# A decoder layer on eight cores: four projection weights are rounded ahead of the copy of the last mixture instead of behind it

## The chip, the cores and the metric

The kernel runs on the 8 cores of one Trainium2 chip, in two dies of four (cores 0 to 3 and 4 to 7). Each core takes two of the 16 samples and computes the whole layer for them. There is no exchange between cores, but all of them read the same weights from HBM at about the same time. The metric is the device time in microseconds of the slowest core. Each core has five engines with queues of their own: PE (matrix products), DVE (vector operations), ACT (activations and copies), POOL (vector operations, slower) and SP, which here only issues DMA transfers. An engine works through its own queue in order, and semaphores are the only tie between queues.

## The reference, cut to what matters

The layer is self-attention, then an attention block that has a self part and a cross part over a context of 1500 rows, then a mixture of 16 experts. The change lies at the seam between the second and the third.

```python
# the attention block, for hidden states x (2 x 56 x 256 on a core) and the context
core = gqa(q, k, v)                     # 16 heads of 128
xout = gqa(qx, kx, vx)                  # 16 heads of 128, keys and values from the context
cat  = concatenate([core, xout])        # 4096 columns
catq = div_clamp_fp8(cat, proj_smooth)
x    = x + (catq @ wproj.T) * (proj_in_scale * proj_w_scale)
# then layer norm, gating over 16 experts, the best 4 mixed, added to x
```

`wproj.T` is 4096 by 256. It is float32, and since the matrix unit takes rounded operands (fp32r), a weight is split into a rounded upper part and the remainder, each of which is multiplied.

## The kernel before, in words

The part in question is `context_phase`. The 2 x 16 x 56 query rows of a core make 14 chunks of 128 rows. Each is scored against the 1500 context rows, put through a softmax, turned and split into `PT_hi` and `PT_lo`, and multiplied with the context (`mix`, L1432). Six groups of two or three chunks make six mixtures, numbered 0 to 5. A mixture ends in PSUM. ACT copies it to `c_UT` (`mixture`, L1274), PE multiplies it by the value weights (`project_out`, L1443; "out" below), and DVE scales and quantises the result into `xout` (`quantised_output`: L1374, then L104 to L108). The last mixture, number 5, feeds the last six heads.

The projection weights come in 16 pieces of 256 KB, called c = 0 to 15 here, two heads each. Every piece passes four stations:

- SP loads it into one of six buffers (`load_projection`, L1216; `stageT0` to `2` and `c_stage0` to `2`, so piece c uses buffer c mod 6). The load of a piece c from 6 on waits until the remainder of piece c-6 has been taken from the same buffer.
- ACT rounds it (`projection_hi`, L1286) into `cT_hi` (c = 0 to 4 and 15), `wk_hi` (5 to 8) or `PT_hi` (9 to 14).
- POOL takes the remainder of even pieces and DVE of odd ones (`projection_lo`, L1196), into `cT_lo`, `wk_lo` or `PT_lo`.
- PE multiplies (`project`, L1458 for the upper part, L1459 for the remainder), four matmuls for a piece, summed in one bank. Pieces 0 to 7 belong to the core heads. Pieces 13, 14 and 15 belong to the heads of the last group and wait until its quantising is done.

Behind piece 15 DVE adds the sum to `x` (L1395), and the expert phase begins: layer norm, transposes, gating, and a loop over 16 experts whose weights `w1` ACT, POOL and DVE split in the same manner (L128 and L135).

The order in each queue is written out by `context_order()`. Every step has a due time in units of one chunk, and the steps are sorted by it; each engine then takes its own steps from that list. `C_SPLIT` holds the due times of rounding (p_hi) and, 0.05 later, of the remainder (p_lo), as (count, first, last), spread evenly. The copy of mixture 5 is due at 13 + 1.9 + 1.58 = 16.48, its quantising at 17.12. `context_loads()` sorts the loads of SP in the same way, with `C_PROJECT_LOADS` for the pieces. A due time sets only the place in the queue, never a moment.

## Time and profile before

| what | us |
|---|---|
| runs of the kernel before | 401.93, 403.76, 404.19; median 403.76 |
| the profiled execution | 402.9 |
| its span on the slowest core, 0 | 401.1 |
| spans of cores 1 to 7 | 396.8, 396.3, 396.9, 398.8, 395.6, 396.0, 396.7 |
| PE, DVE, ACT, POOL busy on core 0 | 371.6, 245.6, 226.8, 141.7 |

The span runs from the first to the last instruction of a core. The profiled execution lasted 1.8 us longer than the span of its slowest core. Times within the span are counted from that core's first instruction. A busy PE is not the same as PE on the path: around the seam it is DVE and ACT that PE waits for.

### The profile page before, as it was taken

The page shows a single profiled execution, that of the slowest core. Times are in us where ns is not written, and L with a number is a line of the kernel's source. Part 1 is how long each engine was busy: PE and PEld are TensorE (multiplying, and loading weights), DVE is VectorE, ACT ScalarE, POOL GpSimd, SP SyncE. Part 2 cuts the span into 40 slices and gives each one's busy share as a digit, 9 for nine tenths or more (in the row PEclk, how much of TensorE's full clock was granted, in tenths as well). Part 3 has the DMA queues.
Part 4 walks back from the last instruction along what each step waited for, and adds up shares of the span by engine and source line. Part 5 has one row for each costly group of instructions (what it writes and reads, how often), then busy time and mean ns, then how long its engine had stood idle before and what let it go on. Part 6 is the DMA issues. An engine that isn't in the chain of part 4 may idle for free.

```text
span 401.1 us, 5894 instructions; the slowest of 8 cores (395.6 to 401.1 us)
## 1 busy us (share of the span) xinstructions
PE 371.6 (93%) x2009; PEld 299.1 (75%) x2009; DVE 245.6 (61%) x564; ACT 226.8 (57%) x452; POOL 141.7 (35%) x129
## 2 busy tenths in 40 slices
PE   4697999998999998988899999998999999889997
PEld 4355766886766775677679999997999988757775
DVE  1873746653684677872554465338336475799994
ACT  1253676543757776561878567356546664546642
POOL 2232458648356453571103021003110154534430
PEclk9599999999999999998999999999999999998999
DMA  6938171650564320016586514134452038999500
GB/s 128 320 91 210 61 232 31 187 180 0 126 156 139 132 98 6 12 68 146 129 204 171 148 45 149 45 77 117 116 137 99 26 107 249 333 302 337 180 1 13
DMA packets 21133, 53.21 MB, mean 133 GB/s; under 512 B 2816, under 2 KB 7888, under 8 KB 20976
## 3 DMA queue, kind: packets, MB, share of 16 engines
q1 hardware_dynamic: 20288, 51.53, 44.4%
q10 hardware_dynamic: 816, 1.30, 1.6%
q8 instruction: 17, 0.28, 0.3%
q14 instruction: 12, 0.10, 0.1%
HBM read 52.62 MB, written 0.21 MB: 132 GB/s over the span
## 4 chain that ended last, share of the span: by engine, by line
PE 65%; DVE 16%; DMA 6%; ACT 6%; issue 4%; POOL 2%; SPq 1%; DVEq 0%; POOLq 0%; ACTq 0%
PE banks L1432 15%; PE banks L222 11%; PE banks L1410 10%; PE banks L1679 4%; PE banks L1418 4%; PE banks L634 3%; PE banks L972 3%; PE banks L1693 3%; DMA a_b_raw<-attn_b_dram 2%; DMA w<-w_dram 2%; PE banks L669 2%; ACT c_P L1248 2%; DMA inv_dev<-deviation_rows 1%; DVE c_P L1349 1%; DVE kss L206 1%
## 5 line engine op out<-in xcount | busy, mean ns | idle before, releaser
L1364 DVE TENSOR_TENSOR PT_lo<-banks,PT_hi 125x512 fp32r<-125x512 f32 x42 | 27.7, 685 | 38.0 <-ACT PT_hi L1261 37.9
L1261 ACT ACTIVATE PT_hi<-banks 125x512 fp32r<-125x512 f32 x42 | 23.8, 596 | 37.9 <-PE banks L1418 37.9
L1432 PE MATMUL banks<-PT_hi,c_c_hi 125*128 125x256 f32 (+1 forms) x144 | 44.3, 308 | 0.2 <-issue 0.2
L1432 PE MATMUL banks<-PT_lo,c_c_hi 125*128 125x256 f32 (+1 forms) x144 | 43.3, 301 | 0.0
L1432 PE MATMUL banks<-PT_hi,c_c_lo 125*128 125x256 f32 (+1 forms) x144 | 43.3, 300 | 0.0
L1320 POOL TENSOR_TENSOR c_c_lo<-sq,c_c_hi 125x768 fp32r<-125x768 f32 x8 | 14.9, 1871 | 78.3 <-ACT c_c_hi L1294 78.3
L180 ACT ACTIVATE sq<-banks 125x512 f32<-125x512 f32 x48 | 28.8, 599 | 23.0 <-PE banks L222 22.8
L206 DVE TENSOR_REDUCE kss<-sq 125x4 f32<-125x512 f32 x48 | 32.4, 681 | 14.2 <-ACT sq L180 13.9
L198 POOL TENSOR_TENSOR krs<-kss,mhalf 125x16 f32<-125x16 f32 x12 | 35.4, 2948 | 1.0
L1410 PE MATMUL banks<-cT_hi,q_hi 128*128 128x500 f32 x84 | 35.0, 416 | 0.6 <-ACT rows L237 0.6
L1410 PE MATMUL banks<-cT_hi,q_lo 128*128 128x500 f32 x84 | 33.5, 399 | 0.0
L1410 PE MATMUL banks<-cT_lo,q_hi 128*128 128x500 f32 x84 | 33.3, 396 | 0.0
L634 PE MATMUL banks<-w,a_xT 128*112 128x512 f32 x48 | 24.6, 639 | 6.1 <-DMA w<-w_dram 6.1
L1255 ACT ACTIVATE c_P<-c_P,c_rsum 128x500 f32<-128x500 f32 x42 | 28.5, 704 | 2.5 <-DVE c_rsum L1359 2.5
L1248 ACT ACTIVATE c_P<-c_P,c_ebias 128x1500 f32<-128x1500 f32 x14 | 21.7, 1549 | 13.7 <-DVE c_ebias L1355 13.7
L1418 PE MATMUL banks<-ident,c_P 128*125 128x128 f32 x168 | 24.2, 278 | 4.6 <-ACT c_P L1255 3.4
L1349 DVE CUSTOM_DVE_ANT_0 c_P<-banks,inv_dev 128x1500 f32<-128x1500 f32 x12 | 20.6, 1719 | 12.1 <-PE banks L1410 12.1
L1418 PEld LDWEIGHTS banks<-ident,c_P 128*125 128x125 f32 x168 | 22.0, 187 | 8.0 <-ACT c_P L1255 6.4
L1432 PEld LDWEIGHTS banks<-PT_hi,c_c_hi 125*128 125x128 f32 x144 | 27.2, 189 | 0.7 <-issue 0.4
L1432 PEld LDWEIGHTS banks<-PT_lo,c_c_hi 125*128 125x128 f32 x144 | 27.3, 189 | 0.5
L1432 PEld LDWEIGHTS banks<-PT_hi,c_c_lo 125*128 125x128 f32 x144 | 27.3, 189 | 0.0
L972 PE MATMUL banks<-w,b_xq 128*112 128x512 f32 x48 | 22.6, 594 | 0.7 <-ACT tok L840 0.7
(300 smaller groups left out, 929.5 us busy)
## 6 DMA issues: line engine op xcount, KB each, us to landing
w<-w_dram SPq DMA_DIRECT2D x24, 512.0 KB, 6.3
d_w_raw<-w_dram SPq DMA_DIRECT2D x8, 512.0 KB, 10.3
d_w<-w_dram SPq DMA_DIRECT2D x15, 256.0 KB, 11.1
stageT<-ctxT_dram SPq DMA_DIRECT2D x14, 250.0 KB, 6.0
sq<-ctx_dram SPq DMA_DIRECT2D x8, 375.0 KB
stageT<-proj_w_dram SPq DMA_DIRECT2D x9, 256.0 KB, 5.5
spare<-attn_wo_dram SPq DMA_DIRECT2D x4, 512.0 KB, 5.7
sq<-w_dram SPq DMA_DIRECT2D x4, 512.0 KB, 10.1
```

The lines of the kernel that those rows point to most:

```text
L180: act.activation(k.sq[u % 4], k.p_keys[u % 2][0:TT_C], ACT.Square, scale=float(D) ** -0.5).then_inc(k.k_squared, 1)
L198: pool.tensor_tensor(out, sums, half, ALU.pow).then_inc(k.k_powed, 1)
L206: dve.tensor_reduce(out, k.sq[u % 4], AX_X, ALU.add).then_inc(k.k_summed, 1)
L222: ins = pe.matmul(k.p_keys[u % 2][0:TT_C].rearrange("p g e -> p (g e)"), x[:, kc, t0:t0 + TT_C], w[:, kc, half * CH:(half + 1) * CH], star ...
L634: pe.matmul(k.pj[n % 2], xT[:, kc, :], k.w[n % NW][:, kc, :], start=kc == 0, stop=False)
L972: ins = pe.matmul(k.pj[n % 2], xq[:, X_SOURCE[kind], kc, :], k.w[(NA + n) % NW][:, kc, :], start=kc == 0, stop=kc == KC - 1)
L1248: act.activation(P[i % 2][:], P[i % 2][:], ACT.Exp, scale=SCALE, bias=ebias[:, i % 2:i % 2 + 1], accum_out=esum[:, i % 4:i % 4 + 1]).then_ ...
L1255: act.mul(at, at, rsum[:, i % 4:i % 4 + 1]).then_inc(scaled, 1)
L1364: dve.tensor_tensor(k.PT_lo[0:TT_C, at[0], at[1], :], turned_at(i, r), k.PT_hi[0:TT_C, at[0], at[1], :].bitcast(F32), ALU.subtract).then_i ...
L1410: ins = pe.matmul(scores(i)[:, t, :], x[:, kc, b, m * QR:(m + 1) * QR], c[:, kc, :], start=n == 0, stop=n == len(terms) - 1)
L1418: ins = pe.transpose(turned_at(i, r)[:, a, :], P[i % 2][:, j * TT_C:(j + 1) * TT_C], k.ident[:])
L1432: ins = pe.matmul(mixed_at(n, kc), c[:, j, kc * 128:(kc + 1) * 128], p[0:TT_C, slots(n), j, :], start=j == 0 and t == 0, stop=j == NT_C - ...
```

## The change

Three numbers in two tables of due times. Ten of the pieces had been due between 15.37 and 17.44 and are now due between 15.0 and 16.46. The last two were due at 17.79 and 19.23 and are now due at 16.5 and 16.6. The loads of the last ten pieces were due between 15.83 and 21.11 and are now due between 13.5 and 14.0.

```diff
-C_SPLIT = ((4, 13.23, 14.89), (10, 15.37, 17.44), (2, 17.79, 19.23))
+C_SPLIT = ((4, 13.23, 14.89), (10, 15.0, 16.46), (2, 16.5, 16.6))
-C_PROJECT_LOADS = ((6, 11.64, 11.81), (10, 15.83, 21.11))
+C_PROJECT_LOADS = ((6, 11.64, 11.81), (10, 13.5, 14.0))
```

ACT's queue at the end of the context phase, as a difference from before to after. The rows of L1286 are pieces 8 to 15 in order, and `c_UT` is the copy of mixture 5.

```order
 L1286 ACTIVATE wk_hi<-stageT2 128x512
 L1286 ACTIVATE PT_hi<-c_stage0 128x512
-L1274 ACTIVATE c_UT<-banks 128x256 x2
 L1286 ACTIVATE PT_hi<-c_stage1 128x512
 L1286 ACTIVATE PT_hi<-c_stage2 128x512
 L1286 ACTIVATE PT_hi<-stageT0 128x512
 L1286 ACTIVATE PT_hi<-stageT1 128x512
+L1274 ACTIVATE c_UT<-banks 128x256 x2
 L1286 ACTIVATE PT_hi<-stageT2 128x512
 L1286 ACTIVATE cT_hi<-c_stage0 128x512
```

The copy has moved back over pieces 10, 11, 12 and 13; nothing else changes place on ACT.

DVE's queue at the same point, again as a difference. The first two rows are the remainders of pieces 9 and 11, the rows with a sign those of 13 and 15, and L1374 to L108 are the quantising of the last group.

```order
@@ -361,4 +361,6 @@
 L1196 TENSOR_TENSOR PT_lo<-c_stage0,PT_hi 128x512
 L1196 TENSOR_TENSOR PT_lo<-c_stage2,PT_hi 128x512
+L1196 TENSOR_TENSOR PT_lo<-stageT1,PT_hi 128x512
+L1196 TENSOR_TENSOR cT_lo<-c_stage0,cT_hi 128x512
 L1374 TENSOR_TENSOR c_y<-banks,rsm 128x336
 L104 TENSOR_SCALAR c_y<-c_y 128x336
@@ -367,6 +369,4 @@
 L107 TENSOR_TENSOR c_yw<-c_y,c_ym 128x336
 L108 TENSOR_TENSOR xout<-c_yw,c_ym 128x6x56
-L1196 TENSOR_TENSOR PT_lo<-stageT1,PT_hi 128x512
-L1196 TENSOR_TENSOR cT_lo<-c_stage0,cT_hi 128x512
 L1395 SCALAR_TENSOR_TENSOR x<-banks,c_osc,x 112x256
 L292 BN_STATS d_stats<-x 112x6
```

The remainders of 13 and 15 have moved from behind the last quantising to ahead of it. The queues of PE, POOL and SP are row for row the same as before: on SP the loads already stood behind every other load of the phase, and nothing lies between the old and the new due times.

## Rows read from the trace of the kernel before

**Rows 1.** Spans and granted clock by core.

```profile
core 0: 401.1 us, clock 0.979
core 4: 398.8 us, clock 0.978
```

**Rows 2.** Core 0, the chain that ended last, at the seam: start, us, what.

```profile
334.88 1.04 ACT PT_hi L1286 x2
...
341.04 0.69 DVE PT_lo L1196
341.74 1.71 DVE cT_lo L1196
```

**Rows 3.** Core 0, ACT in order of time: start, us, instruction [idle before, its releaser].

```profile
334.22 0.66 ACT L1274 ACTIVATE c_UT<-banks 128x256 f32<-128x256 f32 x2 [3.40 <-PE banks L1432]
...
336.91 1.29 ACT L1286 ACTIVATE PT_hi<-stageT 128x512 fp32r<-128x512 f32 x2 [0.48 <-DMA stageT<-proj_w_dram]
338.83 0.63 ACT L1286 ACTIVATE cT_hi<-c_stage 128x512 fp32r<-128x512 f32 x1 [0.62 <-DMA c_stage<-proj_w_dram]
340.36 1.06 ACT L128 ACTIVATE q_hi<-sq 128x1024 fp32r<-128x1024 f32 x1 [0.90 <-DMA sq<-w_dram]
```

**Rows 4.** Core 0, SP in order of time: when the loads were issued.

```profile
325.34 5.53 SPq L1216 DMA_DIRECT2D c_stage<-proj_w_dram  x3
330.92 1.38 SPq L1216 DMA_DIRECT2D stageT<-proj_w_dram  x3
```

**Rows 5.** Core 0, issue of piece 13 at 331.4: size, us to landing.

```profile
stageT<-proj_w_dram SPq DMA_DIRECT2D x1, 256.0 KB, 5.5
```

**Rows 6.** Core 1, issue of piece 13 at 327.8: size, us to landing.

```profile
stageT<-proj_w_dram SPq DMA_DIRECT2D x1, 256.0 KB, 3.4
```

**Rows 7.** Core 0, issue of a w1 load at 337.7: size, us to landing.

```profile
d_w_raw<-w_dram SPq DMA_DIRECT2D x1, 512.0 KB, 9.3
```

**Rows 8.** Core 0, DVE in order of time.

```profile
335.94 1.35 DVE L1196 TENSOR_TENSOR PT_lo<-c_stage,PT_hi 128x512 fp32r<-128x512 f32 x1 [4.22 <-ACT PT_hi L1286]
337.22 0.49 DVE L1374 TENSOR_TENSOR c_y<-banks,rsm 128x336 bf16<-128x336 f32 x1
337.75 0.81 DVE L104 TENSOR_SCALAR c_y<-c_y 128x336 bf16<-128x336 bf16 x1
338.59 1.23 DVE L105 TENSOR_SCALAR c_ym<-c_y 128x336 uint16<-128x336 uint16 x1
339.85 0.25 DVE L106 TENSOR_SCALAR c_ym<-c_ym 128x336 bf16<-128x336 bf16 x1
...
344.26 0.48 DVE L1395 SCALAR_TENSOR_TENSOR x<-banks,c_osc,x 112x256 f32<-112x256 f32 x1 [0.82 <-PE banks L1459]
```

**Rows 9.** Core 0, POOL in order of time.

```profile
336.70 3.01 POOL L1196 TENSOR_TENSOR PT_lo<-stageT,PT_hi 128x512 fp32r<-128x512 f32 x2
341.49 1.40 POOL L135 TENSOR_TENSOR q_lo<-sq,q_hi 128x512 fp32r<-128x512 f32 x1 [1.78 <-ACT q_hi L128]
```

**Rows 10.** Core 0, PE in order of time.

```profile
334.38 0.28 PE L1459 MATMUL banks<-cT_lo,core 128*112 128x256 f32 x1
334.93 1.59 PE L1443 MATMUL banks<-c_UT,c_wv 128*128 128x112 f32 x12 [0.28 <-ACT c_UT L1274]
336.29 0.35 PE L1458 MATMUL banks<-wk_hi,core 128*112 128x256 f32 x1
...
340.00 0.28 PE L1459 MATMUL banks<-PT_lo,xout 128*112 128x256 f32 x1
...
343.49 0.37 PE L1458 MATMUL banks<-cT_hi,xout 128*112 128x256 f32 x1 [0.50 <-DVE cT_lo L1196]
```

**Rows 11.** Core 1, PE in order of time, the first of piece 13.

```profile
339.10 0.56 PE L1458 MATMUL banks<-PT_hi,xout 128*112 128x256 f32 x1 [2.46 <-DVE PT_lo L1196]
```

**Rows 12.** Core 1, a stretch: us, busy us and instructions per engine, PEclk, DMA share, GB/s.

```profile
338.80:342.30 3.50, 3.20 (x15) 3.20 (x16) 2.19 (x3) 1.38 (x2) 2.92 (x2) 0.51 0.97 304
```

**Rows 13.** Core 0, a stretch of the expert phase, same columns.

```profile
360.00:363.40 3.40, 3.38 (x9) 2.46 (x10) 3.15 (x8) 2.02 (x4) 1.41 (x1) 0.50 1.01 366
```

## The prediction, made before the changed kernel ran

> **What bounds the kernel now.** I read the spans by core first [rows 1]. Core 0 sets the time. Core 4, the next, ends 2.3 us earlier, so I work on core 0 and use core 1 as a witness. Next came the chain that ended last, at the seam where the change lies [rows 2, 3]. From the end of the last mixture it runs through ACT's copy of it, then through ACT's rounding of pieces 10 and 11, because DVE takes the remainder of 11 ahead of the last quantising. It goes on through the quantising, the remainders of 13 and 15 behind it, PE's four matmuls of piece 15, and the addition to x at 344.26 [rows 8, 10]. Last I read each engine in order of time, to see what is ready early and what comes late. ACT sat idle for 3.40 us before the copy, released by PE, and then waited twice for a transfer, until 336.91 for piece 13 and until 338.83 for piece 15 [rows 3]. The 3.40 us look like room for four roundings of 0.64 us. Whether they are room depends on when those pieces land.
>
> **The change, part by part.**
>
> The loads. SP's queue is the same row for row, so nothing is asked for sooner. The waits say the same: from piece 6 on, a load waits for the remainder of the piece six before it. Pieces 9 to 11 were issued between 325.34 and 330.87, pieces 12 to 14 between 330.92 and 332.30 [rows 4]. What they wait for are the remainders of pieces 3 to 8, which the change doesn't move, nor does it move that of piece 9, for which piece 15 waits. So the landings stay: piece 13 at 336.9 and piece 15 at 338.8 [rows 3]. Gain: nothing.
>
> The copy on ACT. It now stands behind piece 13, which begins at 336.91 and takes 0.64 (half of 1.29), so the copy starts at 337.55 instead of 334.22 [rows 3]. That is 3.33 us later. Pieces 10 to 12 are done in the idle time and save ACT nothing, since the transfer of 13 ends last. Queued behind the copy are the rounding of piece 14, at 338.2 to 338.85, and of piece 15, at 338.85 to 339.5, which is where its own landing had put it. The first w1 rounding waits for its load until 340.36 [rows 3] and doesn't move.
>
> The output matmuls. PE starts them 0.05 behind the end of the copy, which takes 0.66, and needs 1.59 [rows 3, 10]. They end at 337.55 + 0.66 + 0.05 + 1.59 = 339.85.
>
> The remainders on DVE. Those of 11 and 13 now lie in time in which DVE is idle. That of 15 can start at 339.5. Alone such an operation takes 0.69 [rows 2]. Beside POOL's remainder of piece 14, which would run from 338.85 to about 340.15, it takes up to 1.35, as the one at 335.94 did beside POOL's [rows 8, 9]. So it ends between 340.2 and 340.85. I take 340.7, since POOL covers its first 0.65 us. The quantising then starts at 340.7, 3.5 us later than its 337.22.
>
> The quantising. It took 337.22 to 341.0, 3.8 us, beside POOL's two remainders that lasted until 339.71 [rows 8, 9]. In it L104 took 0.81 and L105 1.23, while L106, after POOL had stopped, took 0.25 for the same size. With all three at 0.25 it would be 3.8 - 0.56 - 0.98 = 2.3. From 340.7 on POOL is idle until 341.49, when its first w1 remainder starts [rows 9]. L104 would run alone and L105 would meet that remainder. So I take one long operation of 1.2 and two short ones, 3.3 us, with 2.3 and 3.8 as the ends. It is done at 344.0, between 342.5 and 344.7.
>
> The projection behind it. Pieces 5 to 12 need no new quantising. Their 32 matmuls took from 336.29 to 340.12, 0.12 each [rows 10]. They now start at 339.85, lie beside the quantising and end by 343.7, so 0.3 us of that cover is left. Pieces 13, 14 and 15 all follow the quantising. Before, only piece 15 was left, and from its first matmul to the addition took 344.26 - 343.49 = 0.77 [rows 8, 10]. Now there are eight more matmuls, 0.95. The addition starts at 344.0 + 0.04 + 0.77 + 0.95 = 345.76, against 344.26: **1.5 us later**. In terms: the two remainders behind the quantising, 2.4 us of chain [rows 2], are gone; the quantising starts 3.5 later and takes 0.5 less; 0.95 of matmuls has come in. -2.4 + 3.5 - 0.5 + 0.95 = +1.55, the same within rounding. The lower end is PE's: 343.7 + 12 x 0.12 + 0.1 = 345.2, +0.9. With the latest quantising, 344.7, the upper end is +2.2.
>
> What comes behind. From x on, the chain is mostly DVE's and passes the delay on. SP waits for the output matmuls before it issues the gate weights and then w1 for expert 4, so these go 3.3 us later. That load took 9.3 us from issue to landing, standing behind others [rows 7], so a later issue joins a queue that is still full. I cost it at nothing. If the queue ran dry it would cost up to 3.3 us on that load.
>
> So the profiled execution's 402.9 becomes 404.4. It was 0.9 under the median of the runs, 403.76, on whose scale the same sum gives 405.3. I put the forecast between the two, at **404.8** (a middle scale on which the kernel before stands at 403.3).
>
> The core that is last is hit hardest. Piece 13 took 5.5 us to land on core 0 and 3.4 on core 1, which asked 3.6 us sooner [rows 5, 6]. By the time the last core asks, its neighbours are already loading w1. So whichever core is last has its copy held longest.
>
> **Rivals.**
>
> (a) The clock falls in the new hole. PE's last matmul before the output ones is over at 334.66 [rows 10], and they would start at 338.25: 3.6 us with nothing to do, where there were 0.3. On core 1 a wait of 2.46 us ahead of piece 13 [rows 11] was followed by 3.5 us at a granted 0.51, that is 1.2 GHz, in which 15 matmuls ran [rows 12]. At 2.4 GHz and 0.12 each 29 would fit. If the clock is low when the output matmuls start, PE loses up to 1.5 us, of which 0.3 hides beside the quantising. The addition then comes 0.7 to 1.2 later still: +2.2 to +2.7, so 405.1 to 405.6 on the profiled scale and 406.0 to 406.5 on the median's. Against its full price: core 0 already has such a low stretch, of 3.4 us from 360 on, among the expert matmuls that bound it [rows 13]. If the stretch moves to the seam rather than being added, up to 1.5 us come back there, and the net is +0.7 to +1.2, about the forecast.
> The Trainium skill, "TensorE: Matmul & The Clock Gate", Part 1, says that the throttled clock is the default and that activity releases it. By that rule a hole longer than core 1's should throttle core 0 too, which speaks against this change and for (a). The trace agrees on core 1.
>
> (b) Faster: the copy isn't held. If piece 13 landed before the mixture ends, the copy would stay at 334.22 and the output matmuls end at 336.5. The quantising, with DVE free, would run from 336.6 to 340.4, and behind it would stand 12 matmuls: 340.4 + 0.04 + 0.77 + 0.95 = 342.2, 2.1 us sooner, 401.2 on the middle scale, less what overlap with POOL takes back. The deciding point is the landing of piece 13: at 333.6 or sooner the full 2.1, and each microsecond later costs one, so that about 335.7 is the break-even. With core 1's 3.4 us it would land at 334.8 on core 0, for a gain of 0.9. For it: core 1. Against it: on core 0 the row reads 336.91. It needs a run in which no core is a laggard.
>
> (c) DVE and POOL get out of each other's way. With the quantising at 2.3, PE becomes the bound and the delay is +0.9, 404.2 on the middle scale.
> The Trainium skill, "GPSIMD Engine Reference", section 1, says that POOL shares its SBUF interfaces with VectorE. The trace agrees: 1.23 beside POOL against 0.25 alone.
>
> (d) It doesn't do what it says. For the loads that is certain, by SP's queue. For ACT and DVE it isn't, as their queues change.
>
> **How the numbers follow.** The forecast with its ends, +0.9 to +2.2, together with (c) and the moved low stretch: 0.55. (a) at its full price: 0.25. (b): 0.15. Something else in the expert phase: 0.05. The scale itself is uncertain by about 1 us, as runs from 401.93 to 404.19 show. To hold 8 in 10 the range reaches from part of (b), 402.6, to beyond (a), 407.0. About 0.5%, 2 us, is what a measurement of this kernel can tell from no change. Nearly all of the forecast lies inside it, (a) beyond. Of (b) only its full size reaches the other side. That gives faster 0.08, same 0.57, slower 0.35.
>
> **What would show it.** On the slowest core: SP's issues of pieces 12 to 15 at the same distance from the mixture's end; ACT waiting for a stage buffer's transfer ahead of the copy instead of for PE; the remainders of 13 and 15 ahead of L1374 and none behind L108; PE idle over 3 us before L1443 and hardly at all after it. (a) shows as a granted 0.50 at L1443 or L1458, (b) as a copy released by PE. I am wrong if piece 13 lands by the mixture's end on the slowest core, or if the expert phase, which I took as rigid, absorbs or adds more than the seam.

## The result, and the profile after

| | median us | runs |
|---|---|---|
| the kernel before | 401.72 | 20 |
| the changed kernel | 403.47 | 20 |

The ratio is 1.0059, with an interval of 1.0035 to 1.0083. That is 2.4 us slower (0.0059 x 401.7), where I had forecast 1.5. It lies inside the range I gave. It also lies just beyond the 0.5% that a measurement can tell, in the class to which I had given 0.35. The medians in the table are over all 20 executions, while the ratio and everything that follows leave out those in which one die ran slowly, 3 of 20 before and 1 of 20 after.

The spans by core of the changed kernel, to be read beside [rows 1]:

```profile
core 0: 400.0 us, clock 0.983
...
core 2: 402.4 us, clock 0.974
```

The slowest core is now core 2, and the other six end between 392.5 and 395.3. Its last mixture ended at 335.16, on core 0 before it ended at 334.18. PE waits for nothing that the change has moved before that point, so I take this 1.0 us for a difference between two executions. (The eight cores of the kernel before reached that point between 329.10 and 334.18, those of the changed one between 326.49 and 335.16.) To keep it apart, every later time is counted from the end of the last mixture and written with a plus.

The chain that ended last on core 2, at the seam (start, us, what), where before there were [rows 2]:

```profile
332.36 5.24 DMA stageT<-proj_w_dram
337.63 0.63 ACT PT_hi L1286
...
338.43 0.39 ACT c_UT L1274
338.86 1.59 PE banks L1443 x12
...
341.17 0.21 PE banks L1458
...
345.73 0.12 PE banks L1458
...
347.26 0.49 DVE x L1395
```

The chain no longer starts at the mixture. It comes from the transfer of piece 13, which landed at 337.60. From the copy on it is PE's alone down to the addition, and a matmul at 341.17 takes 0.21 where one at 345.73 takes 0.12.

ACT in order of time, to be read beside [rows 3]:

```profile
335.31 0.63 ACT L1286 ACTIVATE PT_hi<-c_stage 128x512 fp32r<-128x512 f32 x1 [2.32 <-DMA c_stage<-proj_w_dram]
336.62 0.63 ACT L1286 ACTIVATE PT_hi<-stageT 128x512 fp32r<-128x512 f32 x1 [0.68 <-DMA stageT<-proj_w_dram]
337.63 0.63 ACT L1286 ACTIVATE PT_hi<-stageT 128x512 fp32r<-128x512 f32 x1 [0.38 <-DMA stageT<-proj_w_dram]
338.16 0.64 ACT L1274 ACTIVATE c_UT<-banks 128x256 f32<-128x256 f32 x2
```

SP in order of time, beside [rows 4]:

```profile
331.88 1.38 SPq L1216 DMA_DIRECT2D stageT<-proj_w_dram  x3
...
340.48 0.33 SPq L1548 DMA_DIRECT2D d_gw<-gate_w_dram  x1
```

ACT now waits three times for a transfer ahead of the copy, and never for PE. The copy comes at +3.00. SP issued piece 13 at -2.80, and on core 0 before at -2.79: nothing was asked for sooner.

DVE, beside [rows 8]:

```profile
338.29 0.85 DVE L1196 TENSOR_TENSOR PT_lo<-stageT,PT_hi 128x512 fp32r<-128x512 f32 x1 [1.63 <-ACT PT_hi L1286]
340.30 0.92 DVE L1196 TENSOR_TENSOR cT_lo<-c_stage,cT_hi 128x512 fp32r<-128x512 f32 x1 [1.16 <-ACT cT_hi L1286]
341.14 0.49 DVE L1374 TENSOR_TENSOR c_y<-banks,rsm 128x336 bf16<-128x336 f32 x1
...
342.52 1.30 DVE L107 TENSOR_TENSOR c_yw<-c_y,c_ym 128x336 bf16<-128x336 bf16 x1
343.86 1.49 DVE L108 TENSOR_TENSOR xout<-c_yw,c_ym 128x336 fp32r<-128x336 bf16 x1
347.26 0.48 DVE L1395 SCALAR_TENSOR_TENSOR x<-banks,c_osc,x 112x256 f32<-112x256 f32 x1 [1.91 <-PE banks L1459]
```

POOL, beside [rows 9], and PE, beside [rows 10]:

```profile
342.25 2.73 POOL L135 TENSOR_TENSOR q_lo<-sq,q_hi 128x512 fp32r<-128x512 f32 x2 [1.58 <-ACT q_hi L128]
...
349.01 0.70 POOL L1601 TENSOR_TENSOR d_rstd<-d_ve,mhalf 112x2 f32<-112x2 f32 x1 [2.52 <-DVEq L296]
```

The second row is the power of the layer norm, 1.75 us behind the start of the addition; it is needed below.

```profile
338.86 1.59 PE L1443 MATMUL banks<-c_UT,c_wv 128*128 128x112 f32 x12 [3.22 <-ACT c_UT L1274]
340.22 0.35 PE L1458 MATMUL banks<-wk_hi,core 128*112 128x256 f32 x1
```

Both remainders stand ahead of the quantising and none behind it. The first three short operations of the quantising took 0.25 each, alone. L107 and L108 then met POOL's two w1 remainders and took 1.30 and 1.49. In e4_best below, alone, they take 0.33 and 0.51. PE stood idle for 3.22 us before the output matmuls.

Two stretches of core 2: us, busy us and instructions per engine, PEclk, DMA share, GB/s. They answer to [rows 12] and [rows 13]:

```profile
340.50:344.00 3.50, 3.50 (x19) 3.50 (x18) 3.33 (x7) 2.63 (x3) 1.92 (x3) 0.51 0.99 384
...
360.00:363.40 3.40, 2.11 (x10) 1.02 (x9) 3.35 (x5) 0.79 (x2) 1.70 (x2) 1.00 1.02 333
```

The granted clock was at its lower level, 1.2 GHz, for 3.5 us, from 1.6 us behind the end of the hole. Such a time at 1.2 GHz is called a low stretch from here on. In the expert phase the granted clock stayed at 1.00, where core 0 before had 0.50.

**Where the 2.4 us stand.** The table is worked out from the rows in order of time of all eight cores, as a mean of the eight. "Copy", "quantising" and "addition" are starts, counted from the end of the last mixture. "Rest" is from the addition to the end of the last addition to x (L1655). "Sum" is addition plus rest, with its smallest and largest core. "Last core" is the sum on the core that ended last.

| kernel | copy | quantising | its length | addition | rest | sum (range) | last core |
|---|---|---|---|---|---|---|---|
| before | 0.04 | 3.04 | 3.81 | 10.07 | 54.28 | 64.34 (64.0 to 64.7) | 64.6 |
| after | 1.91 | 5.32 | 3.39 | 10.66 | 53.68 | 64.34 (63.1 to 67.6) | 64.9 |

The mean over the cores has not moved at all in this execution. What moved is the spread: the sum was the same within 0.7 us on every core, and now it differs by 4.5. The metric is the slowest of eight cores, and it pays for spread. Core 0 shows the top of it. There the quantising started at +6.56, since piece 15 landed only at +5.26. The addition came at +13.11 and the sum was 67.6. If core 0 had been the one to arrive last, this execution would have lost over 2 us more. What the changed kernel does to one execution thus depends on which core is late and on its landings.

### The profile page after: what moved, and what is told of

Same layout as the page of the kernel before. It is cut to its first block, busy times and chain, and to the rows that moved or that the text cites. A ratio compares the mean times of both kernels' runs of the same rounds, so it can differ in the third digit from the quotient of the medians.

```text
span 402.4 us, 5894 instructions; the slowest of 8 cores (392.5 to 402.4 us)
## 1 busy us (share of the span) xinstructions
PE 373.6 (93%) x2009; PEld 300.2 (75%) x2009; DVE 243.6 (61%) x564; ACT 226.6 (56%) x452; POOL 143.9 (36%) x129
## 4 chain that ended last, share of the span: by engine, by line
PE 57%; DVE 24%; ACT 7%; DMA 6%; issue 3%; POOL 2%; SPq 1%; DVEq 0%; POOLq 0%; ACTq 0%
PE banks L1432 13%; PE banks L222 11%; PE banks L1410 11%; PE banks L1418 4%; PE banks L634 4%; PE banks L972 3%; DVE d_l L1644 2%; DMA w<-w_dram 2%; DMA a_b_raw<-attn_b_dram 2%; DVE d_act_f L1650 2%; PE banks L669 2%; ACT c_P L1248 2%; DVE PT_lo L135 2%; DVE d_l L1637 1%; DVE d_a L1636 1%
## 5 line engine op out<-in xcount | busy, mean ns | idle before, releaser
L206 DVE TENSOR_REDUCE kss<-sq 125x4 f32<-125x512 f32 x48 | 32.4, 682 | 13.8 <-ACT sq L180 13.5
L634 PE MATMUL banks<-w,a_xT 128*112 128x512 f32 x48 | 25.9, 666 | 5.2 <-DMA w<-w_dram 5.2
```

Of the source, the lines that this page charges most:

```text
L206: dve.tensor_reduce(out, k.sq[u % 4], AX_X, ALU.add).then_inc(k.k_summed, 1)
L634: pe.matmul(k.pj[n % 2], xT[:, kc, :], k.w[n % NW][:, kc, :], start=kc == 0, stop=False)
```

## Experiments

In the experiments the two steps of a piece can have due times of their own. `C_SPLIT_HI` holds those of the roundings on ACT, `C_SPLIT_LO` those of the remainders on DVE and POOL, which still carry the lag of 0.05:

```diff
-    for times, lags in (..., (spread(*C_SPLIT), C_SPLIT_LAGS), ...):
+    for times, lags in (..., (C_SPLIT_HI, {"p_hi": 0.0}), (C_SPLIT_LO, {"p_lo": 0.05}), ...):
```

OLD stands for the spread dues before the change, NEW for those after. What all of them gave, with the same columns as above (the ratio of an experiment is against the kernel before on the same chip, from 8 to 12 executions, but only 3 for e2_dve_only and 6 for e11_early_remainders):

| kernel | quantising | its length | addition | rest | sum (range) | last core | ratio to before |
|---|---|---|---|---|---|---|---|
| before | 3.04 | 3.81 | 10.07 | 54.28 | 64.34 (64.0 to 64.7) | 64.6 | |
| after | 5.32 | 3.39 | 10.66 | 53.68 | 64.34 (63.1 to 67.6) | 64.9 | 1.0059 [1.0035, 1.0083] |
| e1_act_only | 5.22 | 3.32 | 11.92 | 53.75 | 65.68 (63.3 to 68.2) | 65.1 | 1.0057 [1.0022, 1.0092] |
| e2_dve_only | 6.45 | 3.98 | 13.39 | 53.06 | 66.45 (63.8 to 67.3) | 67.2 | 1.0103 [1.0063, 1.0143] |
| e3_sooner | 3.32 | 2.39 | 7.96 | 54.08 | 62.03 (60.8 to 64.0) | 64.0 | 0.9997 [0.9975, 1.0020] |
| e4_best | 2.42 | 2.40 | 7.59 | 55.39 | 62.98 (60.8 to 64.8) | 64.8 | 0.9988 [0.9966, 1.0009] |
| e5_filled | 7.20 | 4.20 | 13.32 | 53.39 | 66.72 (65.2 to 68.5) | 68.5 | 1.0050 [1.0010, 1.0089] |
| e6_lo15_behind | 5.67 | 3.85 | 12.07 | 53.93 | 66.00 (64.1 to 67.7) | 67.1 | 1.0006 [0.9972, 1.0040] |
| e7_best_rstd | 2.38 | 2.26 | 7.55 | 56.36 | 63.92 (63.7 to 64.2) | 63.8 | 0.9989 [0.9948, 1.0029] |
| e8_before_rstd | 3.04 | 3.94 | 9.60 | 57.33 | 66.94 (66.2 to 67.9) | 66.4 | 1.0046 [1.0015, 1.0077] |
| e9_best_filled | 2.38 | 2.27 | 7.55 | 54.40 | 61.96 (61.2 to 64.2) | 64.2 | 0.9978 [0.9955, 1.0001] |
| e10_rstd_filled | 2.38 | 2.26 | 7.56 | 56.21 | 63.77 (63.2 to 64.8) | 64.6 | 1.0007 [0.9989, 1.0025] |
| e11_early_remainders | 3.04 | 5.53 | 12.68 | 54.05 | 66.73 (64.9 to 68.3) | 68.3 | 1.0088 [1.0060, 1.0117] |
| e12_sooner_filled | 3.41 | 2.38 | 7.98 | 54.61 | 62.59 (61.0 to 64.8) | 64.1 | 0.9976 [0.9949, 1.0003] |

### One half of the change alone: e1 and e2

e1_act_only moves the roundings on ACT and leaves the remainders where they were:

```diff
+C_SPLIT_HI = NEW
+C_SPLIT_LO = OLD
```

> Only ACT's half of the change: the copy of the last mixture stands behind the rounding of piece 13; DVE's queue is that of before. Theory H (the copy is held by the landing of piece 13): on the slowest core the copy is preceded by waits for transfers, starts about 3 us later against the mixture's end than before (0.04 us there), and PE idles about 3.5 us ahead of the output matmuls; the two remainders stay behind the quantising, which now meets less of POOL. Addition to x 0.9 us later than before: ratio 1.002, between 1.000 and 1.006 with a clock that falls in the hole. Rival T (the tail is what counts; holding the copy is harmless because the remainder of piece 15 waits for its own landing anyway): ratio 1.000, and all of the 0.6% sits in the DVE half.

The copy comes at a mean of +2.12 and the addition at +11.92, 1.85 later than before, where I had expected 0.9; the ratio is 1.0057, at the upper end of what I had expected. The rival, that holding the copy is harmless, is out. A stretch of its core 0 (columns as above), and two rows of DVE there:

```profile
337.90:341.40 3.50, 3.50 (x19) 3.50 (x18) 1.06 (x4) 1.34 (x3) 1.27 (x1) 0.51 0.99 274
```

```profile
342.54 1.67 DVE L1196 TENSOR_TENSOR PT_lo<-stageT,PT_hi 128x512 fp32r<-128x512 f32 x1
344.13 1.79 DVE L1196 TENSOR_TENSOR cT_lo<-c_stage,cT_hi 128x512 fp32r<-128x512 f32 x1
```

The delay of the copy is nearly all paid when the two remainders still stand behind the quantising, and on this core they take 3.5 us for the two since POOL is at w1 beside them. On six of the eight cores the clock was low at the seam. How much of the 1.85 is its part isn't separated.

e2_dve_only moves the remainders and leaves the roundings:

```diff
+C_SPLIT_HI = OLD
+C_SPLIT_LO = NEW
```

> Only DVE's half: the remainders of pieces 13 and 15 stand ahead of the last quantising; ACT's queue is that of before, so the copy isn't held. Theory H: the quantising waits for the remainder of 15, which waits for the rounding at 338.8 to 339.5 on the core of the old trace; it starts 3.5 us later than before, beside less of POOL, and 12 matmuls follow. Addition to x 1 to 2 us later: ratio 1.003 to 1.005, with PE idle ahead of piece 13 instead of ahead of the output matmuls. The halves overlap rather than add: both wait for transfers that land at about the same time. Rival A (all of the cost is ACT's): ratio 0.996 to 1.000, since two remainders have left the tail.

This has the highest ratio of all, 1.0103, where I had expected 1.003 to 1.005; it rests on three executions, and its interval overlaps that of e11. DVE and POOL on its core 0, whose mixture ended at 333.51:

```profile
336.56 1.78 DVE L1196 TENSOR_TENSOR PT_lo<-stageT,PT_hi 128x512 fp32r<-128x512 f32 x1
338.25 1.78 DVE L1196 TENSOR_TENSOR cT_lo<-c_stage,cT_hi 128x512 fp32r<-128x512 f32 x1
339.96 0.49 DVE L1374 TENSOR_TENSOR c_y<-banks,rsm 128x336 bf16<-128x336 f32 x1
```

```profile
334.80 1.28 POOL L1196 TENSOR_TENSOR PT_lo<-c_stage,PT_hi 128x512 fp32r<-128x512 f32 x1 [6.19 <-ACT PT_hi L1286]
336.04 3.45 POOL L1196 TENSOR_TENSOR PT_lo<-stageT,PT_hi 128x512 fp32r<-128x512 f32 x2
```

The quantising starts at +6.45 or +6.46 on every core, wherever piece 15 landed (+3.19 to +4.28). It is not a transfer that holds it: three remainders run one behind the other on each engine, side by side, and take up to 1.78 on DVE instead of 0.69. The rounding of the pieces, all behind the copy, sets when this row of six begins. I had expected the landing of piece 15 to hold the quantising, and that was wrong. On core 0, where the quantising met nothing of POOL and the clock stayed up, the addition came at +10.62. The other seven had a low stretch that began between +8.3 and +11.2, and their additions came at +12.79 to +14.73. At the seam the move on DVE alone thus costs more than the move on ACT alone, and the two together cost less than either (+3.3, +1.85 and +0.6 for the addition). In the time of the kernel e1 and the whole change can't be told apart. Early roundings spread the remainders out in time.

### Is it the landings? e3, e6 and e11

e3_sooner is the changed kernel with the remainders of pieces 5 and 7 ahead of the quantising of group 4, which frees the buffers of 11 and 13 sooner:

```diff
+C_SPLIT_HI = NEW
+C_SPLIT_LO = [{5: 14.5, 7: 14.52}.get(n, t) for n, t in enumerate(NEW)]
```

> The changed kernel, and the remainders of pieces 5 and 7 moved ahead of the quantising of group 4 on DVE. They hold the loads of pieces 11 and 13, and through SP's order 12 as well. Theory H: pieces 11 to 13 are issued about 3 us sooner and land before or about when the mixture ends, the copy is released by PE within 0.5 us of the mixture's end, PE's hole ahead of the output matmuls falls from about 3 us to below 1, and the ratio falls from 1.006 to between 0.996 and 1.001 (the remainder of piece 15 still stands ahead of the quantising). Rival B (the queues of HBM are full and issuing sooner lands nothing sooner): the landings stay within 1 us of the old ones and the ratio stays at 1.004 to 1.008.

Piece 13 was issued at -5.41 instead of -2.75 and landed at -1.11 instead of +1.35. The copy is back at +0.06, and the addition comes 2.7 us sooner than in the changed kernel. ACT on core 0 shows the copy released by PE again, at +0.03:

```profile
332.67 1.28 ACT L1286 ACTIVATE PT_hi<-stageT 128x512 fp32r<-128x512 f32 x2
334.59 0.66 ACT L1274 ACTIVATE c_UT<-banks 128x256 f32<-128x256 f32 x2 [0.64 <-PE banks L1432]
```

So the hold by piece 13 is shown, and the new order is a gain at the seam once the landings come in time. In the time of the kernel the gain is nothing: 0.9997. Yet it is real on the cores: over the 12 executions the mean span of the eight is 2.2 us shorter than before (396.9 against 399.0).

e11_early_remainders does the same to the kernel before:

```diff
+C_SPLIT_HI = OLD
+C_SPLIT_LO = [{5: 14.5, 7: 14.52}.get(n, t) for n, t in enumerate(OLD)]
```

> The kernel before, with one thing alone: the remainders of pieces 5 and 7 ahead of the quantising of group 4 instead of behind it, so that pieces 11 to 13 are asked for about 2.7 us sooner. The rounding of pieces 10 to 13 stays behind the copy, and the remainders of 13 and 15 behind the last quantising. Theory, that the reordering needs early landings and early landings need the reordering: at the seam the copy comes at +0.04, as before, the roundings of 10 and 11 still stand ahead of the quantising (start at +3.0) and the two remainders behind it, so the addition to x comes at +9.3 to +10, against 10.07 before and 7.96 in e3_sooner; ratio 0.998 to 1.001. Rival, that the earlier landings did all the work in e3_sooner: the addition comes at about +8.

I missed here. I had the addition at +9.3 to +10, and it came at +12.68; the ratio is 1.0088. DVE and POOL on its core 0, whose mixture ended at 330.24:

```profile
336.19 1.30 DVE L107 TENSOR_TENSOR c_yw<-c_y,c_ym 128x336 bf16<-128x336 bf16 x1
337.53 1.47 DVE L108 TENSOR_TENSOR xout<-c_yw,c_ym 128x336 fp32r<-128x336 bf16 x1
339.03 1.63 DVE L1196 TENSOR_TENSOR PT_lo<-stageT,PT_hi 128x512 fp32r<-128x512 f32 x1
```

```profile
336.03 2.59 POOL L135 TENSOR_TENSOR q_lo<-sq,q_hi 128x512 fp32r<-128x512 f32 x2 [0.26 <-ACT q_hi L128]
```

Whatever lands sooner brings POOL's w1 remainders forward too. They start at +5.8 there, on core 0 before at +7.3 [rows 9], and now lie beside L107 and L108; POOL's bias remainder behind them lies beside the remainder of 13. The clock has a part too: all eight cores had a low stretch at +8 to +10, where before two had one, and on five of them it lasted 6.8 us. The two parts aren't separated. Sooner landings alone are a loss of 3.5 us.

e6_lo15_behind is the changed kernel with the remainder of 15 back behind the quantising:

```diff
+C_SPLIT_HI = NEW
+C_SPLIT_LO = [{15: 17.3}.get(n, t) for n, t in enumerate(NEW)]
```

> The changed kernel with the remainder of piece 15 back behind the last quantising; the remainder of 13 stays ahead. The copy is still held by piece 13 (about 1.9 us in the mean of the cores), but the quantising no longer waits for piece 15. Theory H: the quantising starts right behind the output matmuls, 4.3 us behind the mixture's end in the mean, not 5.3, and one remainder of 0.7 to 1.8 us stands behind it beside eight matmuls of pieces 13 and 14 on PE. Ratio 1.001 to 1.004: better than the changed kernel, not better than before. Rival P (the remainder of 15 costs the same on either side): ratio 1.005 to 1.007.

The profiled execution doesn't decide it. Its landings were later (piece 13 at +2.29 against +1.35), so the copy came at +2.85 and the quantising at +5.67. The distance between the two fell from 3.41 to 2.82, and to 2.3 on the three cores that had their full clock there. I read this as the part that belongs to the remainder of 15. The ratio, 1.0006 [0.9972, 1.0040], is better than that of the changed kernel, but the intervals overlap.

### Both: e4

e4_best puts e3 and e6 together, as the version that should beat both kernels:

```diff
+C_SPLIT_HI = NEW
+C_SPLIT_LO = [{5: 14.5, 7: 14.52, 15: 17.3}.get(n, t) for n, t in enumerate(NEW)]
```

> As the one with earlier loads, and the remainder of piece 15 back behind the quantising, so that nothing that lands late stands ahead of the copy or of the quantising. Theory H: the quantising starts right behind the output matmuls, 2.4 us after the mixture's end, and one remainder, not two, stands behind it. Addition to x 1.5 to 2.5 us sooner than before: ratio 0.994 to 0.997. Rival B: not below 1.000. Rival E (the expert phase sets its own pace, by landings of its weights): addition sooner, ratio 1.000.

The seam did what I wanted. The quantising starts at +2.38 and the addition at +7.55 on seven of eight cores, 2.5 us sooner than before. It is PE's floor: copy, output matmuls and the projection in one row. Yet the ratio is 0.9988, where I had expected 0.994 to 0.997. The rest has grown by 1.1. PE on its core 7, the last one, behind the addition at 343.52:

```profile
345.24 2.56 PE L1660 MATMUL banks<-core 128*112 128x112 f32 x24
349.34 0.41 PE L1663 MATMUL banks<-ident,d_xn 112*128 112x112 f32 x2 [1.54 <-DVEq L299]
349.52 1.16 PE L1667 MATMUL banks<-d_b_r,hot 128*112 128x512 f32 x4
351.32 0.82 PE L1679 MATMUL banks<-q_hi,d_x_hi 128*112 128x512 f32 x2 [0.63 <-DVE q_lo L135]
```

and POOL there, which DVE waits for with its L276:

```profile
344.29 1.28 POOL L135 TENSOR_TENSOR q_lo<-sq,q_hi 128x512 fp32r<-128x512 f32 x1 [0.39 <-ACT q_hi L128]
345.70 1.26 POOL L1598 TENSOR_TENSOR d_b_r<-d_b_raw,d_b_r 16x512 fp32r<-16x512 f32 x1
347.05 0.70 POOL L1601 TENSOR_TENSOR d_rstd<-d_ve,mhalf 112x2 f32<-112x2 f32 x1
```

Two things take the gain back. POOL is still at w1 and at the bias when the variance is ready, so the power of the layer norm (the variance to the power -1/2, `d_rstd`) starts a mean of 3.23 us behind the addition where it was 2.49 before. And PE has holes of 1.54 and 0.63 us there. On four cores the clock fell at +15 or +16, on two more between +12 and +13.

### What takes the gain back? e7 to e10 and e12

e7_best_rstd is e4 with the power of the layer norm (`d_rstd`) ahead of POOL's second w1 remainder and of the bias remainder; e8_before_rstd does that alone to the kernel before:

```diff
-            for e in range(EARLY):
+            for e in range(EARLY - 1):
                 w1_lower(pool, k, e, 0)
...
+            pool.wait_ge(k.ln_var, 3)
+            pool.tensor_tensor(rstd[:], ve[:], k.mhalf[0:T2, 0:2], ALU.pow).then_inc(k.ln_rstd, 1)
+            w1_lower(pool, k, EARLY - 1, 0)
             pool.wait_ge(b_copied, 1)
```

> The version whose gain did not reach the end (addition to x 2.5 us sooner, ratio 0.999), and on POOL the power of the layer norm taken out from behind the second w1 remainder and the bias remainder, to stand right behind the first w1 remainder. Theory E (the gain is given back because the power waits for POOL, whose work waits for w1's landings): the power starts 1.6 to 1.9 us behind the start of the addition instead of 3.2, the stretch from the addition to the last instruction shortens by about 1.4 us, ratio 0.994 to 0.997. Rival L (it is the landing of w1 itself, or the clock, that holds what follows): power sooner, but the expert loop starts no sooner, ratio 0.998 to 1.001.

> The kernel before, with the same move of the power on POOL and nothing else. In its trace the power waited for POOL on four of eight cores, by 0.8 to 1.6 us, but not on core 0, the slowest, where both were ready together. Theory E: ratio 0.997 to 1.000, less than what the same move gives on top of the version with earlier loads, because here the addition comes late enough. If it gives as much here as there, the move is worth something by itself and says nothing on where the gain went.

I missed both. The power came at +1.68 behind the addition, as I had wanted, but e7's ratio is 0.9989 and not 0.994 to 0.997, with a rest of 56.4. e8 is slower than before by 1.8 us where I had expected no loss. So this move doesn't pay. That doesn't show that the wait for POOL was free: the move put another cost in its place. DVE on core 3 of e7, and POOL:

```profile
342.40 1.24 DVE L276 SCALAR_TENSOR_TENSOR d_shift<-d_mv,d_rstd 112x1 f32<-112x1 f32 x1 [0.87 <-POOL d_rstd L1597]
343.67 1.50 DVE L277 TENSOR_SCALAR d_xn<-x,d_rstd,d_shift 112x256 f32<-112x256 f32 x1
```

```profile
342.33 1.28 POOL L135 TENSOR_TENSOR q_lo<-sq,q_hi 128x512 fp32r<-128x512 f32 x1
```

In e4 the two operations of DVE took 0.16 and 1.26. The work that POOL had put off now runs beside the normalising, and L276, an operation on one column, takes 1.24. It ends at 343.64, and POOL's remainder at 343.61. All eight cores had a low stretch, from somewhere between +12.9 and +15.6 on, of 3.4 to 10.2 us.

e9_best_filled and e10_rstd_filled put matmuls without use into PE's holes behind the addition, in e4 and in e7. e12_sooner_filled does so in e3:

```diff
-FILL = (7, 5, 9, 24)
+FILL = (7, 5, 9, 33)        # e10: 32, e12: 31
...
             for e in range(NPH):
                 hidden_bias(e)
+            keep_busy(pe, k, 5)     # e10: 12, e12: 5
             pe.wait_ge(x_hi_done, KC)
```

> The same as e4_best, with nine more idle-time matmuls on PE ahead of the transposes of the layer norm (24 become 33, about 0.11 us each) and five between the bias matmuls and the first expert, both in time in which PE had nothing to do there (0.9 to 1.4 and 0.6 us). Theory: the 2.5 us that e4_best gains at the seam are given back because these two holes let TensorE's clock fall at +13 to +16 us behind the mixture, on 6 of 8 cores. With the holes filled the low stretch at that place should go, the time from the addition to x to the end should fall from a mean of 55.4 us back to about 54, and the kernel should be 0.9 to 1.5 us faster than before: a ratio of 0.995 to 0.997. Rival: the granted clock falls some time in the expert phase whatever stands in the holes; then the low stretch turns up later, the mean stays at 55 to 55.5 and the ratio at 0.999.

> The same as e7_best_rstd (the power of the layer norm ahead of POOL's second w1 remainder and the bias remainder), with eight more idle-time matmuls on PE ahead of the transposes and twelve behind the bias matmuls, which fill the holes of 1.0 and 1.55 us seen there. Theory, that the low clock behind those holes is what costs: e7's low stretch at +15, which all eight cores had, goes, its first six expert matmul groups take 1.6 us again instead of 3.1, the mean rest falls from 56.4 to about 54.5, and the ratio is 0.994 to 0.997. Rival, that the longer normalising beside POOL (1.25 and 1.51 us where 0.17 and 0.5 stood) is the whole cost: the rest stays above 55.5 and the ratio at 0.999 or more.

> The same as e3_sooner, with seven more idle-time matmuls ahead of the transposes (its hole there was 0.93 us) and five behind the bias matmuls (0.63 us). Theory of the clock behind the holes: e3_sooner had the addition to x 2.1 us sooner than the kernel before and a rest of 54.1 us, about as before, yet a ratio of 0.9997; if the holes cost it clock, the rest falls to 53.5 and the ratio to 0.995 to 0.997. Rival, that the matmuls are just heat or get in the way: rest 54.1 or more, ratio 0.999 to 1.002.

e9 bears the theory of the clock out as far as the clock goes. The low stretch between +12 and +16 was on six cores and is on none. The rest is 53.6 to 53.8 on the six cores without any low stretch and 56.4 to 56.6 on the two that still had one at +26. Those two differ from the six in a second thing, though: their power started +3.83 and +3.97 behind the addition, and on the six at +1.9 to +2.8. The first expert matmuls on core 3 of e9, and a stretch around them (columns as above):

```profile
338.33 3.44 PE L1660 MATMUL banks<-core 128*112 128x112 f32 x33
342.88 0.41 PE L1663 MATMUL banks<-ident,d_xn 112*128 112x112 f32 x2 [1.10 <-DVEq L299]
...
344.06 1.28 PE L307 MATMUL banks<-ident 128*128 128x128 f32 x10
345.09 0.71 PE L1679 MATMUL banks<-q_hi,d_x_hi 128*112 128x512 f32 x2
```

```profile
341.00:344.50 3.50, 2.40 (x18) 2.04 (x18) 2.90 (x6) 1.18 (x5) 1.53 (x2) 1.00 0.99 301
```

A hole of 1.10 us was left here, and the clock stayed at 1.00. Which of the two fillings was needed isn't separated. The kernel is at 0.9978 [0.9955, 1.0001], 0.9 us faster, which is just short of what I expected, with an interval that still touches no change.

e12 is at 0.9976 [0.9949, 1.0003], but its trace doesn't bear the theory out. Four of its eight cores had a low stretch among the experts, as in e3, and the rest is 54.6 against 54.1 there. Its ratio can't be told from that of e3 either.

In e10 the low stretch between +12.9 and +15.6 is gone from all cores as well. But the rest of a core without any low stretch is 55.6, against 53.6 to 53.8 in e9, and the ratio is 1.0007 where I had expected 0.994 to 0.997. So both causes are real in e7, and they can be told apart: the clock there cost about 0.8 us (56.4 - 55.6), and POOL's work beside the normalising 1.9 net of what the earlier power saves (55.6 - 53.7).

**The price of the power and of a low stretch.** The rows of the eight cores of each kernel, e7, e8 and e10 left out, give both. On cores with their full clock behind the addition the rest follows the start of the power (counted from the addition) microsecond for microsecond. In the changed kernel it is 52.8 with the power at +1.75 (core 2), 53.3 at +2.25 (core 6) and 53.9 at +2.84 (core 5), and in e4 54.4 at +3.34 (core 0). (With the power at +1.75 it is 52.5 in the kernel before, and in e9 and e12, where matmuls were added, it doesn't fall below 53.3.) A low stretch among the experts, at +24 to +30, adds about 1.6: 54.0 to 54.7 at +1.75, 55.4 at +2.82 (e3, core 0), and the 56.4 and 56.6 of e9. One at +12 to +16 adds less, 0.2 to 1.0 and once, in e12, 1.5. In e4 the late power therefore costs 1.5 (3.23 - 1.75) of a mean rest of 55.4, and the low stretches about 1.1. Of the 1.0 us between the mean rests of e4 and e9 about half is the power, at a mean of +2.75 instead of +3.23, and no matmul on PE moves that.

### Does the hole at the seam cost clock? e5

e5_filled is the changed kernel with 24 matmuls without use ahead of the last output matmuls:

```diff
                 if step == "out":
-                    project_out(n)
+                    keep_busy(pe, k, 24 if n == len(GROUPS) - 1 else 0) or project_out(n)
```

> The changed kernel with 24 matmuls on the identity, into a bank nobody reads, put between the mixture's end and the output matmuls. Nothing is moved. Theory C (the clock that falls in PE's hole is part of the price): the hole of about 2 to 3 us is filled with some 2.8 us of matmuls, no core shows a granted 0.50 within 6 us behind the mixture's end, and the ratio falls by 0.2 to 0.3% against the changed kernel's 1.006, to 1.003 or 1.004. The landing's part stays. Rival H alone (the clock has no part, since the low stretch only moves from the expert phase to here): low stretches come back at about 26 us behind the mixture's end, ratio 1.005 to 1.008.

PE on its core 3:

```profile
332.12 5.52 PE L307 MATMUL banks<-ident 128*128 128x128 f32 x48
```

I had meant to fill the hole and overfilled it. The 24 calls are 48 matmuls (each is two passes in the profile) and last 5.5 us, so the quantising starts at +7.20 on all cores, 1.9 later than in the changed kernel. At the seam the clock was low on no core. The addition came 2.66 later than in the changed kernel, yet the kernel isn't slower than that, at 1.0050. It says that a seam without the hole keeps its clock. It doesn't give a clean price. That a later seam costs no more time has to do with the spread over the cores, and is taken up below.

## Why the prediction came out as it did

The steps, each on the core that ended last:

| step | forecast | measured on core 2 |
|---|---|---|
| issue of piece 13 | as before, -2.79 | -2.80 |
| copy of mixture 5 | +3.37, released by piece 13 | +3.00, released by piece 13 |
| output matmuls end | +5.67 | +5.29 |
| quantising starts | +6.52 | +5.98 |
| its length | 3.3, between 2.3 and 3.8 | 4.21 |
| addition to x | +11.58 | +12.10 |
| from there to the end | as before, 54.5 | 52.8 |

**The loads and the copy** were right. The forecasts of the copy and of what follows were 0.4 to 0.5 too late, for the most part because piece 13 took 5.2 us and not 5.5. e3 showed the mechanism: with piece 13 in time the copy is at its old place.

**The length of the quantising** is the term that was mis-sized. I took one long operation and wrote 3.8 as the upper end. Two met POOL, L107 and L108, each about 1 us longer than alone. The upper end was too low, since I had counted POOL's first w1 remainder only [rows 9]. The second followed it without a gap and met L108. Over the cores the length is 2.26, 3.27 or 4.2 to 4.4, as it met none, one or two long overlaps. The Trainium skill, "GPSIMD Engine Reference", section 1, says that POOL shares its SBUF interfaces with VectorE. These runs agree, with 0.33 alone and 1.30 beside POOL for L107.

**Rival (a), the clock,** happened on core 2, in the form that I had put with the forecast, as a low stretch that moves. The 44 matmuls of the projection behind the output ones took 340.45 to 347.15, 6.7 us where 44 x 0.12 is 5.3. So PE lost 1.4, and I had written up to 1.5. How much of it counts can be read off too. PE reached piece 13 at 345.73, 0.38 behind the end of the quantising at 345.35. With a full clock the quantising would have been the bound, and the addition some 0.35 us sooner.

**"The rest is rigid"** is the step that failed. I wrote that the chain behind x passes the delay on. On core 2 the rest was 1.7 us shorter than on core 0 before. Before, every core had exactly one low stretch in this part of the kernel. Two had it at the seam, with an addition at +11.5 and a rest of 52.5. Six had it among the experts, with an addition at +9.3 to +10.1 and a rest of 54.5 to 55.4. All had the same sum within 0.7 us. So the seam and the rest are tied. One tie is TensorE's clock: a core with its low stretch at the seam was spared the one among the experts. I had seen this in [rows 12, 13] and used it for one rival, not for the sum. It is no rule of one stretch for each core, since of the cores of the changed kernel four had none and core 0 had two. The other tie, which I hadn't seen, is POOL: behind an early addition the power waits until POOL is done with w1 and the bias, and behind a late one it doesn't. The power came at +1.98 on core 0 before and at +1.75 on core 2. In the mean it was +2.49 and +2.02, which is most of the 0.6 by which the mean rest fell. With both the sum on core 2 is +2.0 at the seam (12.10 against 10.08) and -1.7 in the rest, +0.3 in all. The other 1.0 of its 402.4 against 401.1 is its later arrival. The profiled execution lasted 404.33 us, and I had put 404.4 for it. That is luck: a rest that I had wrong by 1.7 was made up for by an arrival that stood in no term, and by a seam of +2.0 instead of +1.5.

**Where does the measured +2.4 come from, then?** Mostly from the spread over the cores. The spans of all eight cores are on record for many executions, not for the profiled ones alone. In the changed kernel the slowest core ended on average 4.09 us behind the mean of the eight (19 executions, standard error 0.42), and it was not the same core each time. In three sets of 25 to 32 executions of the kernel before, each on another chip, that distance was 2.29, 2.55 and 2.30 (standard errors 0.13 to 0.21). So 1.5 to 1.8 us of the loss are spread. The mean of the eight stands about still. It is 397.2 in the changed kernel. For the kernel before this comparison has only the times, with a mean of 401.4. In the three sets the time was 4.2 to 4.5 longer than the mean of the cores, which makes 396.9 to 397.2, an estimate. By plain means of the times the loss is 1.8 (403.2 - 401.4), and by the ratio 2.4.

The traces show what can make the spread. The sum ranges over 4.5 us instead of 0.7, with two terms that vary from core to core: the landing of piece 13 (+0.83 to +2.44), which holds the copy, and that of piece 15 (+2.77 to +5.26), which holds the quantising. The overlap with POOL and the low stretches come on top. e5 tells most here. There the quantising started at +7.20 on every core, whatever had landed when, and no clock was low at the seam. The mean of the eight is 2.5 us longer than before, yet the slowest lies only 2.33 behind it (8 executions, standard error 0.43; 2.55 before on that chip). With the seam levelled the extra spread is gone. How much of it is the landings' and how much the clock's isn't separated. For the direction e1, e2 and e6 speak: each puts a landing or a queue of remainders in front of work that was free of it, and each has a wider spread. It was right in this execution that the last core is held longest: of the eight, its copy had the latest start, +3.00.

**Rival (b)** was not met by the kernel as changed, whose copy came at +1.4 at the soonest. On cores 1, 4, 5 and 6, where it came by +1.8 and the quantising met little of POOL, the addition was at +9.1 to +9.8, some 0.6 us sooner than the mean before. e3 is (b) in full. Its seam gained 2.1 us in the mean, the number I had given, and its time nothing.

**Why a gain of 2 us and more at the seam makes so little.** In e3, e4, e9 and e12 the mean sum is 1.4 to 2.4 us shorter than before. On the core that ended last it is 64.0 to 64.8 against 64.6: between 0.6 shorter and 0.2 longer, and this is what the ratios say. Many executions say the same. "Mean" is the change of the mean span of the eight cores against the kernel before on the same chip, "slowest" how far the slowest core lay behind that mean.

| kernel | executions | mean | slowest | slowest, before |
|---|---|---|---|---|
| e3_sooner | 12 | -2.2 | 4.2 | 2.3 |
| e4_best | 11 | -2.1 | 3.7 | 2.3 |
| e9_best_filled | 11 | -2.2 | 3.3 | 2.3 |
| e12_sooner_filled | 10 | -1.8 | 3.0 | 2.3 |
| e5_filled | 8 | +2.5 | 2.3 | 2.6 |
| e8_before_rstd | 12 | +2.7 | 2.4 | 2.6 |

The gain at the seam is there in full in the mean of the cores, and the greater distance of the slowest takes 0.7 to 1.9 us of it back. In e4 and e9 the addition comes at +7.55 on nearly every core, so their spread arises behind it, from the power and the low stretches. In the profiled execution of e3 the last core asked for its pieces as early as the others, but piece 15 landed at +3.20 against a mean of +1.47, and it had a low clock at +25. In e4, e9 and e12 the last core had a low stretch at +25 or +26 too. What puts the clock down there, and whether it strikes the late core more often than others, stays open.

## What to carry to other kernels

- A step that waits for a transfer doesn't belong ahead of one that doesn't, in a queue where the second is on the path. Idle time ahead of it in the profile isn't room unless the data are there by then. Bring the landings forward and change the order together, not one of them alone: e11 and the changed kernel, each one half, lost 3.5 and 2.4 us, and e3, with both, lost nothing and gained 2.1 at the seam.
- For a kernel whose time is the slowest of eight cores, compare the spread of a stretch over the cores, not the mean alone. A change that leaves the mean and widens the spread is a loss, and a gain of 2 us in the mean can vanish in a wider spread.
- Before taking a gain at face value, ask whether the stretch holds a low clock now and where it will be afterwards. Filling the holes that the gain opened further on took about 0.5 us off the mean rest between e4 and e9, though nothing between e3 and e12.
- Look for a second engine's work that the next step waits for. An addition that came 2.5 us sooner brought POOL's power only 1.7 us forward (e4 against before, in the mean).

## What the runs showed of the hardware that I hadn't expected

- A very small operation pays as much beside POOL as a large one. L276, on 112 x 1, took 0.16 alone and 1.24 beside POOL, and it ended 0.03 us behind POOL's own operation (e7, core 3). L107, on 128 x 336, took 0.33 and 1.30; the remainder, on 128 x 512, 0.69 and 1.78.
- Three remainders on DVE beside three on POOL took the same time on every core. In e2, where the roundings behind the copy came at the same distance on all cores, the quantising started at +6.45 or +6.46 on all eight, though the landings of piece 15 differed by a microsecond.
- A low stretch of TensorE's clock lasted 3.4 us in most places, but also 6.8 (e1, e2, e6, e7, e8, e11) and 10.2 (e7, e8). Where it fell changes its price: about 1.6 us among the experts at +24 to +30 (52.8 against 54.4 in e5), mostly 0.2 to 1.0 at +12 to +16. In the kernel before each core had one in this part, at one of three places; in the changed kernel four cores had none, and in e9 six had none.
